# Four graph-attention layers on one core: a bias inside the value matmul, and a reordered last slot

**Trace summary.** How to read it: one execution, slowest core, us unless ns; L and a number is a source line. 1 busy time by engine, 2 the same in 40 slices (tenths; PEclk the granted TensorE clock), 3 DMA queues, 4 the chain that set the end, 5 groups by cost and what they waited for, 6 DMA issues and landing times.

```text
span 2625.9 us, 57993 instructions
## 1 busy us (share of the span) xinstructions
PE 2497.5 (95%) x22272; PEld 2152.3 (82%) x22272; DVE 1984.1 (76%) x4101; ACT 1295.4 (49%) x2641; POOL 1676.2 (64%) x1700
## 2 busy tenths in 40 slices
PE   7999999999998999999999997999999999999996
PEld 7998998998996788888888875778778878887875
DVE  5888888888887667666666756888888887777775
ACT  2344444344443344444344444555555556777775
POOL 6657657657657667666676655655555556777775
PEclk9999999999999999999999998999999999999998
DMA  5111212112115212222222215444444445656563
GB/s 155 42 43 59 68 43 65 62 43 71 52 38 173 62 58 66 62 61 74 60 53 67 61 45 144 111 102 109 117 125 112 102 111 133 164 142 162 145 155 111
DMA packets 377188, 238.28 MB, mean 91 GB/s; under 512 B 201168, under 2 KB 374864, under 8 KB 376912
## 3 DMA queue, kind: packets, MB, share of 16 engines
q1 hardware_dynamic: 363600, 228.28, 32.5%
q10 hardware_dynamic: 13312, 6.30, 1.1%
HBM read 133.84 MB, written 50.33 MB: 70 GB/s over the span
## 4 chain that ended last, share of the span: by engine, by line
PE 58%; DVE 17%; issue 9%; POOL 8%; SPq 3%; ACT 2%; DMA 1%; DVEq 0%; POOLq 0%; ACTq 0%
PE bank L344 14%; PE bank L888 12%; PE pair L888 11%; DVE h_probt L1715 4%; SPq L1397 3%; PE bank L326 3%; PE pair L326 3%; PE bank L1462 2%; PE bank L359 2%; DVE h_mx L1735 2%; DVE h_rec L1757 2%; PE bank L874 2%; DVE h_logitsb L1725 2%; DVE h_logitsa L1725 2%; PE bank L912 2%
## 5 line engine op out<-in xcount | busy, mean ns | idle before, releaser
L1185 POOL TENSOR_TENSOR l_hlo<-l_hf,l_hhi 128x576 fp32r<-128x576 f32 x96 | 134.7, 1432 | 115.2 <-ACT l_hhi L1005 115.2
L412 ACT ACTIVATE l_sides<-bank 128x512 f32<-128x512 f32 x192 | 113.0, 595 | 176.4 <-PE bank L344 176.4
L1462 PE MATMUL bank<-h_hhia,whi 128*128 128x512 f32 x450 | 186.1, 413 | 13.3 <-POOL h_hlob L1873 5.7
L1618 ACT ACTIVATE h_val<-bank 64x192 f32<-64x192 f32 x512 | 168.7, 329 | 44.9 <-PE bank L1470 38.1
L1592 ACT ACTIVATE h_keys<-bank,h_keycol,h_halves 128x512 f32<-128x512 f32 x192 | 138.8, 773 | 95.0 <-PE bank L1462 95.0
L1865 POOL TENSOR_TENSOR h_logitsb<-h_logitsb,h_mx 128x256 f32<-128x256 f32 x192 | 113.7, 616 | 106.6 <-DVE h_mx L1735 104.3
L1462 PE MATMUL bank<-h_hhia,wlo 128*128 128x512 f32 x450 | 177.2, 394 | 0.0
L1082 DVE TENSOR_TENSOR l_val<-bank,l_vec 64x384 f32<-64x384 f32 x256 | 142.3, 556 | 40.2 <-PE bank L888 37.3
L1224 POOL TENSOR_TENSOR l_vdiag<-l_vdiag,l_vec 128x384 f32<-128x384 f32 x128 | 127.6, 1016 | 66.5 <-ACT l_vdiag L986 66.4
L1865 POOL TENSOR_TENSOR h_logitsa<-h_logitsa,h_mx 128x256 f32<-128x256 f32 x192 | 114.6, 621 | 86.1 <-DVE h_mx L1735 83.8
L1082 DVE TENSOR_TENSOR l_val<-pair,l_vec 64x384 f32<-64x384 f32 x256 | 142.3, 556 | 32.3 <-PE pair L888 28.6
(11 more groups left out here) (267 smaller groups left out, 7843.2 us busy)
## 6 DMA issues: line engine op xcount, KB each, us to landing
h_strips<-x SPq DMA_DIRECT2D x128, 192.0 KB, 3.7
h_pieces<-h_logitsa SPq DMA_DIRECT2D x224, 96.0 KB, 2.2
h_pieces<-h_logitsb SPq DMA_DIRECT2D x224, 96.0 KB, 2.2
l_hf<-xt SPq DMA_DIRECT2D x16, 864.0 KB, 5.4
l_x<-x SPq DMA_DIRECT2D x32, 384.0 KB, 3.2
h_za<-x SPq DMA_DIRECT2D x16, 768.0 KB, 4.8
h_zb<-x SPq DMA_DIRECT2D x16, 768.0 KB, 4.9
l_x<-x SPq DMA_DIRECT2D x15, 768.0 KB, 4.6
```

The lines of the kernel that those rows point to most:

```text
L412: nc.scalar.activation(sides[:, k % KC, :, :, 1 - k // KC, :], ring[k % RING][:, :].rearrange("p (g h i) -> p g h i", h=2, i=Q), ACT.Copy)\
L1185: nc.gpsimd.tensor_tensor(hlo[:, c, :], hf[:, c, :], hhi[:, c, :], ALU.subtract).then_inc(lo_done, 1)
L1462: mm = nc.tensor.matmul(ring[k % 2][:, :], ww[:, c, m * P:(m + 1) * P], hh, start=(c == 0 and j == 0), stop=(c == KC - 1 and j == 2))
L1618: ins = nc.scalar.activation(val[S * p:S * p + S, 2 * t + b, :, p, 0:HD], src[S * b:S * b + S, :, p, :], ACT.Copy)
```

**Timings so far.**

| | us |
|---|---|
| time, median of three runs (range) | 2629.74 (2628.63 to 2631.68) |
| time of the profiled execution | 2627.68 |
| its span | 2625.9 |
| TensorE busy | 2497.5 (95%) |
| VectorE busy | 1984.1 (76%) |
| GpSimd busy | 1676.2 (64%) |
| ScalarE busy | 1295.4 (49%) |
| in 510 us of the third layer (1640 to 2150): TensorE, VectorE, ScalarE, GpSimd busy | 473.41, 420.80, 289.66, 282.63 |
| last 44 us of the span: the same four | 20.86, 24.73, 18.09, 21.82 |
| first product of the first layer on TensorE with split weights starts at | 16.31 |

**Task.**

```python
x = _layernorm(x + L0(x, adj, ...)); x = _layernorm(x + L1(x, adj, ...))
x = _layernorm(x + L2(x, adj, ...)); x = _layernorm(x + L3(x, adj, ...))

def L2(x, encoding_bias, Wq, Wk, Wv, bv, Wo, bo):        # third layer, 12 heads of 32
    q, k = heads(x @ Wq.T), heads(x @ Wk.T)
    v = heads(x @ Wv.T + bv)
    a = q @ k * 384 ** -0.5 + encoding_bias               # rows of zeros only count as padding
    a = nan_to_num(softmax(where(all(a == 0), -inf, a)))
    return (a @ v) @ Wo.T + bo

def L3(x, adj, Wq, bq, Wk, bk, Wv, bv, beta):             # fourth layer, 12 heads of 32
    q, k, v = heads(x @ Wq + bq), heads(x @ Wk + bk), heads(x @ Wv + bv)
    s = where(adj > 0, q @ k / sqrt(32) + beta * adj, -9e15)
    return softmax(s) @ v
```

**Modification.**

- Third layer: the bias bv enters the value product as a tenth matmul of each value tile, with 128 x 128 constants ("pick") against a tile that holds the high part of bv in 64 rows and the low part in 64 others ("rowhalf"). GpSimd no longer adds bv to the contexts, and the transposes wait for the division. VectorE prepares the two constant tiles once, between the second and the third layer.
- Last slot: TensorE makes the third chunk of scores ahead of the contexts of the slot before; VectorE takes its maxima ahead of the divisions; ScalarE takes the last exponentials and starts the transfers ahead of copying the values out; SyncE and ScalarE start 8 transfers each (before: 12 and 4). The last statistics begin after half of the tiles; normalisation is shared by ScalarE and VectorE, two tiles each, and stored in halves.
- First pass of the first layer: the three low parts of the rows are taken by VectorE, not by GpSimd.

```diff
@@ first pass, VectorE
         split_weights(sh, dve, "hi", 0, 1)
+        for c in range(KC):
+            dve.wait_ge(hi_done, c + 1)
+            nc.vector.tensor_tensor(hlo[:, c, :], hf[:, c, :], hhi[:, c, :], ALU.subtract).then_inc(lo_done, 1)
         maxima(0)
@@ first pass, GpSimd
         pool.wait_ge(sh.const_in, sh.const_count)
-        low_parts(0)
         split_weights(sh, pool, "lo", 0, 3)
@@ third and fourth layer, SyncE
-                for w in range(P // SQ if project(n) else 3):
+                for w in range(P // SQ if project(n) else 3 if n + 1 < slots else 2):
...
-        store(slots - 1)
+        for half, done in ((0, y_done), (1, y_half)):
+            tiles = slice(T // 2 * half, T // 2 * (half + 1))
+            sync.wait_ge(done, slots if half == 0 else 1)
+            sync.dma_start(x_outs[1][groups - 1][:, tiles, :], z[(slots - 1) % 2][:, tiles, :])\
+                .then_inc(stored[(slots - 1) % 2], 16)
@@ TensorE
-        def row_major(hi, lo, w, out):
+        def row_major(hi, lo, w, out, biased=False):
             terms = [(hh(c), ww[:, c, :]) for hh, ww in ((hi, sh.whi[w]), (hi, sh.wlo[w]), (lo, sh.whi[w]))
                      for c in range(KC)]
+            if biased:
+                terms += [(pick[:, :], rowhalf[:, 0, :])]
...
             row_major(lambda c: high(n)[:, c, rows], lambda c: hlo[n % 2][:, c, rows], weight(n, 2),
-                      ring[t % 2][:, 0:D])\
+                      ring[t % 2][:, 0:D], biased=project(n))\
                 .then_inc(v_done, 1)
...
         def outputs_turned(n, ts):
             for t in ts:
-                pe.wait_ge(ob_done, T * n + t + 1)
+                pe.wait_ge(n_done, T * n + t + 1)
...
             before, more = project(n - 1), n + 1 < slots
+            if not more:
+                chunk_scores(n, 2)
             if n:
                 for t in range(T):
                     output(n - 1, t)
-                chunk_scores(n, 2)
+                if more:
+                    chunk_scores(n, 2)
                 value(n, 0)
@@ ScalarE
-            for t in range(T):
+            for t in range(T if n + 1 < slots else T // 2):
                 ins = nc.scalar.activation(z[n % 2][:, t, :], z[n % 2][:, t, :], ACT.Identity, scale=FR[:, t:t + 1],
                                            bias=FB[:, t:t + 1])
...
+            if not more:
+                exponential(n, 4)
+                exponential(n, 5)
+                load_pieces(n)
@@ VectorE
         def final_stats(n):
             if project(n):
                 dve.wait_ge(w_evac, T * (n + 1))
-            else:
-                dve.wait_ge(x_used, 2 * n + 2)
             for t in range(T):
+                if not project(n):
+                    dve.wait_ge(x_used, 2 * n + t // 2 + 1)
                 ins = nc.vector.bn_stats(stats[:, t, :], z[n % 2][:, t, :])
...
+        dve.wait_ge(vec_in, 16 * 2)
+        nc.vector.tensor_scalar(pick[:, :], halves[:, 0:1].broadcast_to([P, P]), 1.0 / HD, None, ALU.mult)
+        steps.after(nc.vector.tensor_copy(rowhalf[:, 2, :], rowvec[:, 0, :]))
+        nc.vector.tensor_tensor(rowhalf[S:P, 0, :], rowvec[S:P, 0, :], rowhalf[S:P, 2, :], ALU.subtract).then_inc(bias_ready, 1)
+        nc.vector.tensor_copy(rowhalf[0:S, 0, :], rowhalf[0:S, 2, :]).then_inc(bias_ready, 1)
         rows_turned(1)
...
+            if not more:
+                maxima(n, 4)
+                maxima(n, 5)
             if n:
                 for t in range(T):
                     divide(n - 1, t)
-            maxima(n, 4)
-            maxima(n, 5)
+            if more:
+                maxima(n, 4)
+                maxima(n, 5)
...
+        dve.wait_ge(fb_done, slots)
+        for t in range(T // 2, T):
+            row = z[(slots - 1) % 2][:, t, :]
+            ins = nc.vector.tensor_scalar(row, row, FR[:, t:t + 1], FB[:, t:t + 1], ALU.mult, ALU.add)
+        ins.then_inc(y_half, 1)
@@ GpSimd
         def outputs_in(n):
             for t in range(T):
                 pool.wait_ge(n_done, T * n + t + 1)
-                if project(n):
-                    nc.gpsimd.tensor_tensor(o[:, t, :], o[:, t, :], rowvec[:, 0, :], ALU.add).then_inc(ob_done, 1)
-                else:
-                    pool.wait_ge(biased, n - groups + 1)
...
-            if before:
-                outputs_in(n - 1)
             take_off(n, 4)
             take_off(n, 5)
```

More of the change, by code:

```diff
@@ L1303, in heads_pass @@
     rec = sb("rec", [P, T, H])
+    sb = placed(sh.rest_at)
     small = sb("small", [P, 3, T])
@@ L1306, in heads_pass @@
     aggr = sb("aggr", [P, T, 2])
+    pick = placed(sh.sides_at)("pick", [P, P], F32R)
     at_low = [sh.early_at + (4 * S + 2 * S) * 4]
@@ L1323, in heads_pass @@
     rowvec = sb("rowvec", [P, 3, D])
+    rowhalf = placed(after_val + (sh.rows_at - after_val) % 256)("rowhalf", [P, 3, D], F32R)
     adjp = [sb(f"adjp{a}", [P, 2, T, SQ]) for a in "ab"]
@@ L1359, in heads_pass @@
     pt_done = sem("pt_done")
-    ob_done = sem("ob_done")
+    bias_ready = sem("bias_ready")
     biased = sem("biased")
@@ L1373, in heads_pass @@
     y_done = sem("y_done")
+    y_half = sem("y_half")
     dve_steps = sem("dve_steps")
@@ L1420, in sync_program @@
         load_adj(0)
-        for k in range(3):
+        for k in range(2):
             sync.dma_start(rowvec[:, k, :], rowvec_d[k]).then_inc(vec_in, 16)
@@ L1433, in sync_program @@
         load_weights(sh, sync, 17, 19)
+        sync.wait_ge(bias_ready, 2)
+        sync.dma_start(rowvec[:, 2, :], rowvec_d[2]).then_inc(vec_in, 16)
         for n in range(slots):
@@ L1445, in sync_program @@
                     load_x(n + 1)
-        store(slots - 1)
+        for half, done in ((0, y_done), (1, y_half)):
[3 more added lines that the diff above has]
+                .then_inc(stored[(slots - 1) % 2], 16)
         for a in range(2):
-            sync.wait_ge(stored[a], 16 * groups)
+            sync.wait_ge(stored[a], 16 * (groups + a))
     def tensor_program(pe):
@@ L1473, in value @@
         def value(n, t):
+            if n == 0 and t == 0:
+                pe.wait_ge(bias_ready, 2)
             if t < 2:
@@ L1605, in load_pieces @@
             act.wait_ge(pt_done, T * n)
-            w = 3
             for v in range(STRIPS):
-                nc.scalar.dma_start(pieces[SQ * v:SQ * v + SQ, w, :, :, :].rearrange("p m t a -> p m (t a)"),
-                                    logits[n % 2][SQ * w:SQ * w + SQ, :, v, :, :].rearrange("p m t a -> p m (t a)"))\
-                    .then_inc(pieces_loaded, 16)
+                for w in range(3 if n + 1 < slots else 2, P // SQ):
+                    nc.scalar.dma_start(pieces[SQ * v:SQ * v + SQ, w, :, :, :].rearrange("p m t a -> p m (t a)"),
+                                        logits[n % 2][SQ * w:SQ * w + SQ, :, v, :, :].rearrange("p m t a -> p m (t a)"))\
+                        .then_inc(pieces_loaded, 16)
         def values_out(n, t):
@@ L1665, in scalar_program @@
             if n:
-                if not before:
+                if not before and more:
                     exponential(n, 4)
                 values_out(n, 1)
-                exponential(n, 4 if before else 5)
+                if more:
+                    exponential(n, 4 if before else 5)
             if before:
@@ L1675, in scalar_program @@
             values_out(n, 3)
-            if not project(n):
+            if more and not project(n):
                 load_pieces(n)
@@ L1887, in outputs_in @@
                 pool.wait_ge(n_done, T * n + t + 1)
-                if project(n):
-                    nc.gpsimd.tensor_tensor(o[:, t, :], o[:, t, :], rowvec[:, 0, :], ALU.add).then_inc(ob_done, 1)
-                else:
-                    pool.wait_ge(biased, n - groups + 1)
-                    ins = nc.gpsimd.tensor_tensor(z[n % 2][:, t, :], z[n % 2][:, t, :], o[:, t, :], ALU.add)
-                    if t % 2:
-                        ins.then_inc(x_used, 1)
+                pool.wait_ge(biased, n - groups + 1)
+                ins = nc.gpsimd.tensor_tensor(z[n % 2][:, t, :], z[n % 2][:, t, :], o[:, t, :], ALU.add)
+                if t % 2:
+                    ins.then_inc(x_used, 1)
         def final_power(n):
@@ L1903, in gpsimd_program @@
         take_off(0, 3)
-        pool.wait_ge(vec_in, 16 * 3)
+        pool.wait_ge(vec_in, 16 * 2)
         for n in range(slots):
+            if n == groups:
+                pool.wait_ge(vec_in, 16 * 3)
             before, more, alone = project(n - 1), n + 1 < slots, n <= groups
@@ L1948, in shared @@
     sh.power = sb("power", [P, 2, T])
+    sh.rest_at = nc.sbuf_base
     sb("rest", [P, 56])
@@ L1951, in shared @@
     sh.tri = early.enter_context(nc.sbuf_tensor("tri", [P, 4, S], F32))
+    sh.sides_at = nc.sbuf_base
     sh.sides = early.enter_context(nc.sbuf_tensor("sides", [P, 2, S], F32))
```

**Estimate beforehand.** Third-layer slots were taken as bound by a chain of waits through TensorE's stop for GpSimd's low parts. 2629.7 - 1 (third layer) + 1 (preparation) - 3 (start) - 8 (end) = 2618.7, say 2618.5 us; range 2608 to 2623.5.

**After the run.** The kernel now needs 1.6% less time.

The changed kernel takes 2590.02 us (median of four runs, 2588.1 to 2590.46), the kernel before 2630.71 us beside it. The ratio is 0.9844 with a 95% interval of 0.9827 to 0.9861: 40.7 us less, where 11 were forecast.

What follows compares the result with a forecast made beforehand.

Steps and rivals of the forecast that it cites:

- which the change leaves as they are: Third layer: low parts hang on VectorE's maxima, GpSimd's subtraction, ScalarE's copies, all unchanged; net 0 to 3 us less, forecast 1.
- the extra matmuls fit: Third layer: four added matmuls, 0.7 us a slot, 11 us in 16, fit into TensorE's freed time.
- The start: First layer: with VectorE taking GpSimd's low parts, TensorE starts 3 us earlier and the layer keeps it.
- VectorE's preparation: Between the layers: four preparing instructions of VectorE may delay the first maxima by 1 us.
- The end: End of the kernel: earlier transfers, fewer issues, statistics by halves, shared normalisation and a smaller last store save 8 us.
- The transfers: End: maxima and exponentials taken ahead start the transfers some 2.4 us earlier.
- the statistics: End: statistics by halves save 1 us.
- the normalisation: End: normalisation, 2.50 us on ScalarE alone, halves to save 1.2 us.
- Eight issues in place of twelve: End: 8 transfer issues in place of 12, which took 8.11 us, save 2.7 us.
- the two half stores: End: the smaller last store saves about 0.7 us.
- The rival: Third layer: freed wait returns elsewhere, slots 0.7 us longer (11 us); end gains only 3: 2635 us; chance of slower 0.03.

**Why the prediction was wrong.**

The forecast was 2618.5 us, range 2608 to 2623.5; it came to 2590.02.

**The step that failed: "which the change leaves as they are".** The forecast said that TensorE's wait for the bias, 2.4 us in each slot of the third layer, would hardly be saved, because the chain of waits ran through GpSimd's low parts, and those hang on VectorE's maxima. That stop is in the chain, before and after. But the wait was saved, 26.1 us in 400 before and none after, and TensorE did not stand longer in front of the low parts (0.2 us a slot in both). What was wrong is that the change leaves VectorE's part of the chain alone. GpSimd's bias adds ran beside VectorE's divisions, and one step of the division, a mask of 128x12 with both operands in SBUF, took 0.93 us beside an add and takes 0.17 without it. Three such steps in each slot are 2.3 us on VectorE's loop, and the slots fell by 2.3 us, from 36.37 to 34.07; in 16 slots that is 37 of the 40.7 us. This is the main cause: with adds put back into the changed kernel that nothing waits for, the mask took 0.76 us, the slots 35.8 and the kernel 2615.15 us; with the kernel before kept but its mask reading one operand from PSUM, the mask took 0.16 us, the slots 33.8 and the kernel 2592.96 us, with the adds and TensorE's wait for them still in the program. With the bias alone put back on GpSimd, and all else of the change kept, the kernel took 2625.65 us: 35.6 us more.

The trace of before showed it. The forecast took two pieces from the chain of waits; in the same chain, from 1700 to 2100 us, the mask's own pieces are 9.4% before and 3.3% after, which is 3.4 and 1.1 us a slot. The mask has 0.545 to 0.953 us in its list of durations, far more than the reciprocal of the same 12 numbers beside it (0.22). Another step of VectorE with both operands in SBUF, the shift of the normalisation on 4 numbers, takes 0.90 us in most slots and 0.16 in the last one, where GpSimd stands still. The forecast took the duration of each instruction as a property of that instruction.

**Rightly seen: the extra matmuls fit.** Four more matmuls a slot were put at 0.7 us and said to fit into the freed time. They did: TensorE is busy for 398 of 400 us in the third layer after, 372 before. But it is now full. With the kernel before kept and only its mask mended, so without those matmuls, the slots were 33.84 us, 0.23 less than after the change.

**The start, 3 us forecast.** TensorE's first product with split weights did start 3.1 us earlier (16.31 to 13.19). Then it stood 1.8 us in front of the load of the next rows, and at 36 us only 1.6 were left. Other traces show a little more. Three quarters through the first layer, one step of the statistics starts at 710.5 us in the kernel after and at 709.9 and 710.1 in the two made from it; it starts at 712.2 in the kernel before and at 712.8 in the one made from that. So about 2.3 us lasted that far. By the end of the second layer single executions differ too much to tell: the same transpose of VectorE starts at 1566.1, 1567.7 and 1567.4 with the new start, at 1566.8 and 1570.2 without.

**VectorE's preparation, 1 us forecast.** Four instructions ran from 1581.29 to 1584.18, two of them 1.26 and 1.06 us long. From the transpose just named to the first reduction of maxima it took 20.8 us before and takes 23.2 after: 2.4 more (23.3 and 24.7 in the two kernels made from it, 21.6 with only the mask changed). So the first mask of the third layer starts 2.3 us late (1636.24 to 1638.54). The stage up to the second slot still comes out even only because it holds the first four divisions, which are 2.3 us quicker. Start and preparation together, forecast to give 2 us, cost 2.3 in this pair of traces.

**The end, 8 us forecast.** Counted from the first scaling of the last slot (2580.23 before, 2544.78 after) the end took 45.7 us and takes 41.4: 4.3 less. The transfers began 2.2 us sooner within the slot (2.4 forecast); the statistics gave 0.9 (1 forecast); the normalisation 1.2, as forecast. Two terms gave nothing. Eight issues in place of twelve were to save 2.7 us, but from the first issue to the first transpose it is 9.86 us after and was 9.75 before: the issues were done sooner and the transfers landed later, 3.7 us after issue in the median on SyncE's queue, before 2.6. And the two half stores end 4.0 us after the first of them is issued, as the whole one did, where 0.7 was expected. Statistics by halves in the other slots of the fourth layer, not in the forecast, go with another 2.0 us in twelve slots (319.4 to 317.4). With the bias alone put back on GpSimd these slots took 317.9 us, so 1.5 of the 2.0 do not hang on the bias; no run isolates the statistics.

**The rival.** The forecast's way to a slower kernel, the freed wait returning elsewhere in full, did not happen. The opposite one, that removing GpSimd's work would free VectorE, was missing from it.

**What to carry to other kernels.**

When an instruction leaves one engine, look at how long the instructions of the other engines take beside it, not only at who waits for it: a group whose shortest and median durations differ by a factor of two or five for the same size may be waiting inside its busy time, as here, and the list of waits did not show it. Where such a step of VectorE with both operands in SBUF sets the loop, taking one operand from PSUM can mend it: here 38 us for a few lines, in a form that no longer handles rows of zeros only. When two engines' limits lie close, a cure of one ends at the other, here TensorE at 34 us a slot.

**What the runs showed of the hardware.**

A VectorE instruction with two SBUF operands (scalar_tensor_tensor, 128x12) that starts inside a 128x384 add of GpSimd ends 0.02 to 0.03 us after that add, in every slot: 0.94 us beside an add of 1.01, 0.76 beside one of 0.82, 0.17 alone. The profile shows the whole of it as busy time of VectorE. Reciprocal and the dividing multiply, which have at most one operand in SBUF, kept medians of 0.22 and 0.56 us in all five kernels, and the mask with one operand from PSUM took 0.16 in the middle of an add. The Trainium skill, page "SBUF — State Buffer", section "Who interferes with whom", has this rule: a VectorE instruction with two SBUF inputs contends with a GpSimd instruction that reads SBUF, and the one that comes second waits for the whole of the first. The numbers here agree with it: no mask with two SBUF operands that started inside an add ended before that add did.

Sixteen small transfers between partitions, eight on each of two queues and issued in 5.5 us, let their reader start no sooner than twelve and four with 8.1 us of issuing: 9.86 and 9.75 us from the first issue. The other traces repeat it, 9.8 us with the change and 9.8 without.
